# Adjacency product with a residual layer norm: 16 neighbouring rows to a partition, both load queues from the first unit, and a last block in tiles of 128 rows

### Which function is being tuned?

```python
def layernorm(x, eps=1e-05):
    m = jnp.mean(x, axis=-1, keepdims=True)
    v = jnp.var(x, axis=-1, keepdims=True)
    return (x - m) / jnp.sqrt(v + eps)

def reference(x, adj, W, b):
    h = x @ W
    return layernorm(x + (adj @ h + b))
```

### What does the change do?

Four things change.

- Layout: a block's row number is now `16 q + s`. Partition `q` of a quadrant holds 16 neighbouring rows (32 KB apart in HBM) instead of rows 32 apart (1 MB); two neighbouring partitions are 512 KB apart instead of 32 KB. Pieces stay at 2 KB. To make up for it, ScalarE writes the evacuated bank in another order (`by_row`), and `add_x` reads `x_t` in another order.
- Queues: from unit 0 on, SyncE issues quadrants 0 and 1 and ScalarE quadrants 2 and 3. ScalarE's for units 0 and 1 stand ahead of its copies of `x_t`, those for unit 2 between them, and those for units 3 and 4 behind its copies of `h`.
- `rows_ps` has two buffers instead of one.
- The last block is loaded, turned, multiplied, normalised and stored in four tiles of 128 rows. A tile is 4 MB in four lots of 1 MB (one for each `k`), each lot from four transfers of 256 KB. The norm of tile `t` runs while tile `t + 1` comes in, and only the very last lot is turned in two halves. VectorE evacuates the last banks.

```diff
-        adj_v = adj.rearrange("(b s q) (a k w) -> b a k q s w", s=SUB, q=SQ, a=NQ, k=UPB)
+        adj_v = adj.rearrange("(b q s) (a k w) -> b a k q s w", s=SUB, q=SQ, a=NQ, k=UPB)
         out_v = out.rearrange("(b p t) k -> b p t k", b=BLOCKS, t=TILES)
+        out_tile = out.rearrange("(b q t j) k -> b t q j k", b=BLOCKS, q=SQ, t=TILES)[LAST]
+        def by_row(i, subs):
+            return sum_t[:, i, 0:subs * SQ].rearrange("m (q s) -> m s q", s=subs)
...
+        def load_tile(eng, t, quadrants):
+            eng.wait_ge(unit_used, END + t - RING + 1)
+            for k in range(UPB):
                 for a in quadrants:
+                    eng.dma_start(ring[a * SQ:(a + 1) * SQ, (END + t) % RING, k * SPT:(k + 1) * SPT, :],
+                                  adj_v[LAST, a, k][:, t * SPT:(t + 1) * SPT]).then_inc(lot_landed[t][k], 16)
...
             sp.dma_start(x_sb, x.rearrange("(p m) k -> p m k", m=XP)).then_inc(x_landed, 16)
-            for n in range(UNITS):
-                load_unit(sp, n, (0, 2, 1, 3) if n < RING else (0, 1))
-            sp.wait_ge(normed_ready, BLOCKS)
-            sp.dma_start(out_v[LAST], normed[:, LAST % 2, :, :]).then_inc(last_stored, 16)
+            for n in range(END):
+                load_unit(sp, n, (0, 1))
+            for t in range(TILES):
+                load_tile(sp, t, (0, 1))
+            for t in range(TILES):
+                sp.wait_ge(normed_ready, LAST + t + 1)
+                sp.dma_start(out_tile[t], normed[:, LAST % 2, t, :]).then_inc(last_stored, 16)
...
+            load_unit(act, 0, (2, 3))
+            load_unit(act, 1, (2, 3))
             for g in range(GROUPS):
...
                 last.then_inc(x_t_ready, 1)
+                if g == GROUPS - 3:
+                    load_unit(act, 2, (2, 3))
...
+            load_unit(act, 3, (2, 3))
+            load_unit(act, 4, (2, 3))
...
-                nc.scalar.activation(sum_t[:, b % 2, :], acc[b % 2][:, :], ACT.Identity,
-                                     bias=bias_col[:, 0:1]).then_inc(sum_left, 1)
+                nc.scalar.activation(by_row(b % 2, SUB), acc[b % 2][:, :].rearrange("m (s q) -> m s q", q=SQ),
+                                     ACT.Identity, bias=bias_col[:, 0:1]).then_inc(sum_left, 1)
...
+            def multiply_tile(t, k, c):
+                chunk, e = k * CPU + c, c % 2
+                return nc.tensor.matmul(
+                    acc[(LAST + t) % 2][e * F:(e + 1) * F, 0:P], h[:, chunk, :],
+                    ring[:, (END + t) % RING, k * SPT:(k + 1) * SPT, c * SQ:(c + 1) * SQ],
+                    start=(chunk < 2), stop=(chunk >= CHUNKS - 2))
...
+            for t in range(TILES):
+                for k in range(UPB):
+                    dve.wait_ge(lot_landed[t][k], 16 * NQ)
+                    lot = ring[:, (END + t) % RING, k * SPT:(k + 1) * SPT, :]
+                    halves = 2 if (t, k) == (TILES - 1, UPB - 1) else 1
+                    for half in range(halves):
+                        blocks = lot[:, :, half * WIDTH // halves:(half + 1) * WIDTH // halves].rearrange(
+                            "p s (c r) -> p s c r", r=SQ)
+                        nc.vector.transpose(blocks, blocks).then_inc(lot_turned, 1)
+                    if k == 0:
+                        leave(t - 1)
+                    elif k == 2 and t == 0:
+                        row_stats(LAST - 1)
+                        row_moments(LAST - 1)
+                    elif k == 2:
+                        tile_stats(t - 1)
+                    elif k == 3 and t > 0:
+                        tile_scale(t - 1)
+            leave(TILES - 1)
+            tile_stats(TILES - 1)
+            tile_scale(TILES - 1)
```

More of the change, by code:

```diff
@@ L43, in gnn_residual_layernorm @@
     LAST = BLOCKS - 1
-    END = UNITS - 1
+    END = UNITS - UPB
+    SPT = SUB // TILES
     assert XP == 2 * SQ and CHUNKS == XP and SUB * WIDTH >= XP * F
+    assert TILES == UPB and SPT == GPU and TILES * SPT == SUB
     ctx = ExitStack()
@@ L78, in gnn_residual_layernorm @@
         acc = [pb(f"acc{i}", [P, ROWS]) for i in range(2)]
-        rows_ps = pb("rows_ps", [P, TILES, F])
+        rows_ps = [pb(f"rows_ps{i}", [P, TILES, F]) for i in range(2)]
         xt_ps = acc
@@ L87, in gnn_residual_layernorm @@
         unit_landed = [sem(f"unit_landed{i}") for i in range(RING)]
-        lot_landed = [sem(f"lot_landed{i}") for i in range(GPU)]
+        lot_landed = [[sem(f"lot_landed{t}_{k}") for k in range(UPB)] for t in range(TILES)]
         group_turned = sem("group_turned")
         unit_used = sem("unit_used")
+        lot_turned = sem("lot_turned")
+        tile_done = sem("tile_done")
         consts_zeroed = sem("consts_zeroed")
@@ L120, in load_unit @@
                 eng.wait_ge(x_transposed, GROUPS)
-            if n < END:
-                for a in quadrants:
[L123 to L131, removed]
+            for a in quadrants:
+                eng.dma_start(ring[a * SQ:(a + 1) * SQ, n % RING, :, :],
+                              adj_v[b, a, k]).then_inc(unit_landed[n % RING], 16)
+        def load_tile(eng, t, quadrants):
+            eng.wait_ge(unit_used, END + t - RING + 1)
+            for k in range(UPB):
+                for a in quadrants:
+                    eng.dma_start(ring[a * SQ:(a + 1) * SQ, (END + t) % RING, k * SPT:(k + 1) * SPT, :],
+                                  adj_v[LAST, a, k][:, t * SPT:(t + 1) * SPT]).then_inc(lot_landed[t][k], 16)
         @block.sync
@@ L135, in _ @@
             sp.dma_start(x_sb, x.rearrange("(p m) k -> p m k", m=XP)).then_inc(x_landed, 16)
-            for n in range(UNITS):
-                load_unit(sp, n, (0, 2, 1, 3) if n < RING else (0, 1))
-            sp.wait_ge(normed_ready, BLOCKS)
-            sp.dma_start(out_v[LAST], normed[:, LAST % 2, :, :]).then_inc(last_stored, 16)
+            for n in range(END):
[5 more added lines that the diff above has]
+                sp.dma_start(out_tile[t], normed[:, LAST % 2, t, :]).then_inc(last_stored, 16)
             sp.wait_ge(stored[0], BLOCKS // 2 * 16)
             sp.wait_ge(stored[1], (BLOCKS // 2 - 1) * 16)
-            sp.wait_ge(last_stored, 16)
+            sp.wait_ge(last_stored, TILES * 16)
         @block.scalar
@@ L165, in evacuate @@
                 act.wait_ge(unit_used, (b + 1) * UPB)
-                nc.scalar.activation(sum_t[:, b % 2, :], acc[b % 2][:, :], ACT.Identity,
-                                     bias=bias_col[:, 0:1]).then_inc(sum_left, 1)
-            for n in range(RING, UNITS):
+                nc.scalar.activation(by_row(b % 2, SUB), acc[b % 2][:, :].rearrange("m (s q) -> m s q", q=SQ),
+                                     ACT.Identity, bias=bias_col[:, 0:1]).then_inc(sum_left, 1)
+            for n in range(RING, END):
                 load_unit(act, n, (2, 3))
@@ L173, in _ @@
                     evacuate((n - RING + 1) // UPB - 1)
-            evacuate(LAST - 1)
-            evacuate(LAST)
+            load_tile(act, 0, (2, 3))
+            evacuate(LAST - 2)
+            for t in range(1, TILES):
+                load_tile(act, t, (2, 3))
         @block.tensor
@@ L201, in _, with multiply, add_x @@
             pe.wait_ge(h_ready, GROUPS)
-            def multiply(b, k, c, subs):
+            def multiply(b, k, c):
                 chunk, e = k * CPU + c, c % 2
                 return nc.tensor.matmul(
[L206 to L210, removed]
+                    acc[b % 2][e * F:(e + 1) * F, :], h[:, chunk, :],
+                    ring[:, (b * UPB + k) % RING, :, c * SQ:(c + 1) * SQ],
+                    start=(chunk < 2), stop=(chunk >= CHUNKS - 2))
[4 more added lines that the diff above has]
+                    ring[:, (END + t) % RING, k * SPT:(k + 1) * SPT, c * SQ:(c + 1) * SQ],
+                    start=(chunk < 2), stop=(chunk >= CHUNKS - 2))
+            def add_x(bank, subs, b):
                 v = (b % BPQ) * VPB
                 for e in range(2):
-                    at = acc[b % 2][e * F:(e + 1) * F, :].rearrange("k (v e r) -> k e v r", e=2, r=SQ)[:, e]
-                    nc.tensor.matmul(at, ident[:, e * F:(e + 1) * F], x_t[:, v:v + VPB, b // BPQ, :],
+                    at = acc[bank][e * F:(e + 1) * F, 0:len(subs) * SQ].rearrange(
+                        "k (s v e u) -> k e s v u", v=VPB, e=2, u=SQ // SUB)[:, e]
+                    rows = x_t[:, v:v + VPB, b // BPQ, :].rearrange("k v (u s) -> k s v u", s=SUB)
+                    nc.tensor.matmul(at, ident[:, e * F:(e + 1) * F], rows[:, subs.start:subs.stop],
                                      start=False, stop=False)
@@ L220, in to_rows @@
                 pe.wait_ge(sum_left, b + 1)
-                if b > 0:
-                    pe.wait_ge(y_ready, b)
+                if b >= 2:
+                    pe.wait_ge(y_ready, b - 1)
                 for t in range(TILES):
-                    last = nc.tensor.matmul(rows_ps[:, t, :],
+                    last = nc.tensor.matmul(rows_ps[b % 2][:, t, :],
```

(78 more changed lines are left out.)

### Where does the old version spend its time?

How to read it: one execution, slowest core, us unless ns; L and a number is a source line. 1 busy time by engine, 2 the same in 40 slices (tenths; PEclk the granted TensorE clock), 3 DMA queues, 4 the chain that set the end, 5 groups by cost and what they waited for, 6 DMA issues and landing times.

```text
span 817.9 us, 5989 instructions
## 1 busy us (share of the span) xinstructions
PE 578.2 (71%) x2528; PEld 202.4 (25%) x2528; DVE 589.8 (72%) x402; ACT 23.1 (3%) x57; POOL 48.7 (6%) x90
## 2 busy tenths in 40 slices
PE   4740443878688677777786877778777878877775
PEld 4410111222132222222121222222221312222224
DVE  0440444887878887878877897878888787978685
ACT  3200000000000000000000000000000000000000
POOL 0000000010101010100101010101001010101001
PEclk9875766999999999999999999999999999989899
DMA  9999999999999999999999999999999999999970
GB/s 241 216 245 233 243 240 260 306 378 374 376 374 374 371 373 374 375 377 376 377 375 378 376 377 377 375 377 377 378 373 376 372 375 372 374 370 371 334 152 14
DMA packets 136634, 273.06 MB, mean 334 GB/s; under 512 B 4800, under 2 KB 4928, under 8 KB 136480
## 3 DMA queue, kind: packets, MB, share of 16 engines
q1 hardware_dynamic: 73248, 146.94, 57.2%
q10 hardware_dynamic: 62640, 123.77, 44.0%
q0 software_dynamic: 720, 1.97, 0.6%
HBM read 270.57 MB, written 2.10 MB: 333 GB/s over the span
## 4 chain that ended last, share of the span: by engine, by line
DMA 45%; SPq 34%; DVE 16%; PE 4%; issue 0%; DVEq 0%; POOLq 0%; ACT 0%; POOL 0%
DMA ring<-in_adj_dram 45%; SPq L123 34%; DVE ring L286 16%; PE acc L205 3%; PE rows_ps L224 0%; DVEq L270 0%; POOLq L48 0%; DVE stats L266 0%; DVE moments L272 0%; ACT sum_t L166 0%; DVE y L267 0%; DVE normed L255 0%; SPq L135 0%; POOL var_eps L318 0%; DVEq L254 0%
## 5 line engine op out<-in xcount | busy, mean ns | idle before, releaser
L286 DVE STREAM_TRANSPOSE ring<-ring 128x2048 f32<-128x2048 f32 x256 | 571.6, 2282 | 218.0 <-DMA ring<-in_adj_dram 218.0
L205 PE MATMUL acc<-ring,h 128*64 128x512 f32 (+1 forms) x2144 | 523.0, 621 | 222.8 <-DVE ring L286 222.7
L205 PEld LDWEIGHTS acc<-ring,h 128*64 128x64 f32 x2144 | 148.0, 144 | 569.5 <-DVE ring L286 326.4
L318 POOL TENSOR_TENSOR var_eps<-moments,eps 128x4 f32<-128x4 f32 x16 | 3.0, 189 | 757.5 <-DVE moments L272 757.5
L224 PEld LDWEIGHTS rows_ps<-fold,sum_t 128*128 128x128 f32 x128 | 31.1, 327 | 13.2 <-issue 12.2
L224 PE MATMUL rows_ps<-fold,sum_t 128*128 128x64 f32 x128 | 33.3, 403 | 0.8 <-ACT sum_t L166 0.8
L166 ACT ACTIVATE sum_t<-acc,bias_col 128x512 f32<-128x512 f32 x16 | 11.0, 687 | 771.4 <-PE acc L205 577.3
L320 POOL TENSOR_TENSOR rstd<-var_eps,minus_half 128x4 f32<-128x4 f32 x16 | 16.6, 1039 | 1.3
L186 PE MATMUL acc<-ident,ring 128*64 128x128 f32 x128 | 9.2, 304 | 9.3 <-DMA ring<-in_x_dram 9.3
L216 PE MATMUL acc<-x_t,ident 128*64 128x256 f32 x64 | 13.5, 496 | 0.0
L266 DVE BATCH_NORM_STATS2 stats<-rows_ps 128x6 f32<-128x64 f32 x64 | 9.4, 205 | 5.0 <-PE rows_ps L224 5.0
(11 more groups left out here) (16 smaller groups left out, 4.2 us busy)
## 6 DMA issues: line engine op xcount, KB each, us to landing
ring<-in_adj_dram SPq DMA_DIRECT2D x136, 1024.0 KB, 26.6
ring<-in_adj_dram ACTq DMA_DIRECT2D x116, 1024.0 KB, 17.5
ring<-in_x_dram SPq DMA_DIRECT2D x1, 2048.0 KB, 8.4
ring<-in_adj_dram ACTq DMA_DIRECT2D x8, 256.0 KB, 14.7
ring<-in_adj_dram SPq DMA_DIRECT2D x8, 256.0 KB, 17.7
out_dram<-normed POOLq DMA_DIRECT2D x15, 128.0 KB, 5.6
out_dram<-normed SPq DMA_DIRECT2D x1, 128.0 KB, 1.7
w<-in_L_gnn_W_dram ACTq DMA_DIRECT2D x2, 16.0 KB, 8.3
```

The costliest lines, as they stand in the source:

```text
L205: return nc.tensor.matmul(acc[b % 2][e * F:(e + 1) * F, subs.start * SQ:subs.stop * SQ], h[:, chunk, :], ring[:, (b * UPB + k) % RING, sub ...
L286: nc.vector.transpose(blocks, blocks).then_inc(group_turned, 1)
```

### What were the times without the change?

| what | value |
|---|---|
| median of two runs | 821.93 us |
| profiled execution | 820.02 us |
| its span | 817.9 us |
| TensorE busy | 578.2 us (71%) |
| VectorE busy | 589.8 us (72%) |
| DMA engines, packets and bytes | 136634 packets, 273.06 MB |
| mean rate over the span | 334 GB/s |
| granted TensorE clock, mean | 0.912 of full speed |

### What did the forecast say?

The prediction took the kernel to be bound by its `adj` stream: 726 us at 376 GB/s, plus about 2, 4 and 4 us, plus 9 us of tail, gave 745 us span and, with about 4 more, 749 us; range 738 to 780.

### Did it help?

Run time went down by 7.7%.

The kernel after takes 760.31 us, the median of 11 runs (755.79 to 769.70), and the kernel before 825.57 us, the median of 10 (819.85 to 840.19). The ratio is 0.9227 with a 95% interval of 0.918 to 0.9275; it leaves out executions that lie over 1.5% above the fastest of their kernel, so it differs a little from the quotient of the medians. The profiled execution of the kernel after took 755.3 us, with a span of 753.5 us for the 817.9 of before.

The account below looks back on a forecast made before the run.

Parts of the forecast that it names:

- The stream, predicted to end at 736 us: Stream of `adj`: 273.06 MB at 376 GB/s take 726 us, plus about 2 us start, 4 us ScalarE, 4 us `x`.
- ScalarE's queue was expected to run dry for 4 us: Start of the kernel: some 4 us added for ScalarE's queue running dry while it copies `x_t` and `h`.
- The reason given for the two rates: Stream of `adj`: both queues at work reach 376 GB/s, SyncE's queue alone 219 GB/s or a little less.
- The sum: Whole kernel: stream, additions and some 9 us of tail give 745 us span, about 4 more as measured time: 749 us.
- The rival, that the new layout slows HBM down to one queue's rate: Whole stream: rows 1 MB apart across 16 engines give 219 GB/s, kernel about 1265 us; slower by over 2%: chance 0.09.
- The tail: After the last data: 2.2 us turning, 2 us matmuls, then one tile's evacuation, norm and store; some 9 us, today 25.
- only one lot of 1 MB is left: End of the new kernel: one 1 MB lot remains behind the last data, 2.2 us of turning and 2 us of matmuls.
- the last one alone as the prediction read it: End of the kernel before: only the last unit, begun at 788.22 us, was read as unturned, within 25 us of work.
- 4 us from span to time: Whole kernel: about 4 us added to the 745 us of span to get the measured time of 749 us.

### Why was the prediction right, and where it was not?

**Main cause.** The kernel is bound by its stream of `adj`, and the change lets that stream write both halves of SBUF at once from the first unit on. Dividing the first five units between the queues, SyncE writing partitions 0 to 63 and ScalarE 64 to 127, alone took the kernel from 831.11 to 771.07 us; taking that division back out of the kernel after left 821.67 us. And it is the place of writing that counts: with both queues busy all the time, but writing quadrants 0 and 1 together and then 2 and 3, the kernel after took 1204.84 us at 220 GB/s, while writing 0 with 2 and 1 with 3 it runs at 376 GB/s.

**The stream, predicted to end at 736 us, ended at 736 us.** Two errors cancel in this, and that is luck. ScalarE's queue was expected to run dry for 4 us while it copies `x_t` and `h`; it did not, for from 20 to 40 us the stream already ran at 378 GB/s. On the other side 376 GB/s was held only up to 400 us. From 400 to 684 us it was 371 to 374, and with the 256 KB transfers of the last block 349 to 360, which costs some 2 us and 3 us against 376.

**The reason given for the two rates was wrong.** The prediction read the 219 and 376 GB/s of the trace as one queue's rate and two queues' rate. Two queues that both wrote the same 32 partitions reached 224 GB/s (1191.27 us), and a single queue nearly alone reached 402 GB/s when it wrote all 128 partitions, in the load of `x` (in pieces of 16 KB, not of 2 KB). With the columns read together exchanged and the places of writing kept, the rate stayed at 366 GB/s; with the places of writing exchanged and the reading kept, it fell to 226. The sum survived because the change carries the division that had already run at 376 GB/s, SyncE on partitions 0 to 63 and ScalarE on 64 to 127, to the start; the prediction did not ask for that side by side, so this part of it is luck.

The trace of the kernel before held the answer. Its DMA view from 41 to 60 us, in bins of 0.475 us, and then the view of its queues from 53 to 60 us (packets, MB, share of 16 engines):

```profile
GB/s 216 242 224 241 203 207 207 207 203 207 207 211 224 259 241 349 371 358 379 366 362 379 367 341 276 216 207 207 207 207 207 207 207 203 207 207 207 207 203 207
```

```profile
DMA packets 724, 1.44 MB, mean 206 GB/s; under 512 B 20, under 2 KB 20, under 8 KB 724
...
q1 hardware_dynamic: 366, 0.74, 54.6%
q10 hardware_dynamic: 358, 0.70, 51.8%
```

From 53 to 60 us both queues are at work, and the rate is one queue's. SyncE had moved 11.6 MB by 53 us: the 2.1 MB of `x` and a little over nine transfers of 1.05 million bytes, in the order 0, 2, 1, 3. So it was on quadrant 2, while ScalarE was on 2 and 3, both on partitions 64 to 127. From 48 to 52 us, when SyncE was on quadrant 0 and ScalarE on 2, the two moved 341 to 379 GB/s.

Nor is it neighbours as such that are slow. In the kernel with the new layout alone SyncE had moved 56.04 MB by 309.5 us (`x` and 51.4 transfers) and ScalarE 36.41 MB (34.7 transfers), so SyncE was on quadrant 1 and ScalarE on quadrant 2, neighbours on the two sides of partition 64; by the same count the pairs 1 with 2 and 0 with 3 fill about three quarters of its steady stretch, which ran at 370 to 379 GB/s.

The Trainium skill says in SBUF — State Buffer, section "Door 1: The DMA port swizzle", that partitions 0 to 31 and 0 to 63 reach the same 8 of 16 ports, good for about 218 GB/s, and that 64 to 127 reach the other 8. The traces agree: 219 GB/s for one quadrant, 220 for two neighbours, 376 for one in each half. The Trainium skill also says, on the same page SBUF — State Buffer in the section "Can I just issue two DMAs to hit both halves?", that two transfers at partitions 0 and 64 bring only 6% over one. Here two queues that are kept supplied, one on each side, bring 72% (376 over 219), and the measurement decides.

**The rival, that the new layout slows HBM down to one queue's rate and the kernel to 1265 us, did not come.** With the layout alone the kernel took 831.3 us for 831.11, a ratio of 1.0028 (0.9976 to 1.008). The layout even helps together with the queues: with the old layout and the new division the stream began at 345 GB/s and ended near 752 us, with both it began at 378 and ended at 736. The early stretches of the two differ in the layout alone, so these early GB/s are its share; the prediction took 376 for granted. This rests on one trace with the old layout; two more with the new one ran at 371 and 370 GB/s there (in one ScalarE evacuates block 13 before it issues the first tile's loads, in the other the columns of `adj` that quadrants 1 and 2 read are exchanged). The 16 us between the two ends are too much, as the first execution was the slowest of its kernel and the second the fastest of its own: by the medians, 771.07 and 760.31, the layout and the tiled last block together are worth 11 us. Why the old layout is slower when the queues run in step was not tried.

**The tail was mis-sized: 9 us predicted, 17.5 us measured.** The failed step is "only one lot of 1 MB is left". What it priced was right: from the turning of the last lot (744.72 us) to the end took 8.8 us. But VectorE was not that far. When the last data landed, near 736 us, VectorE had all four lots of the last tile still to turn, as its timeline of the kernel after shows (start us, us, engine, line, operation, tiles, count, and the idle time before it):

```profile
688.23 0.63 DVE L316 BATCH_NORM_STATS2 stats<-rows_ps 128x6 f32<-128x64 f32 x4 [5.36 <-PE rows_ps L256]
...
702.76 2.27 DVE L380 STREAM_TRANSPOSE ring<-ring 128x2048 f32<-128x2048 f32 x1
...
736.66 2.30 DVE L380 STREAM_TRANSPOSE ring<-ring 128x2048 f32<-128x2048 f32 x1
...
744.72 2.36 DVE L380 STREAM_TRANSPOSE ring<-ring 128x1024 f32<-128x1024 f32 x2
...
750.87 0.25 DVE L357 TENSOR_SCALAR normed<-centred,rstd 128x64 f32<-128x64 f32 x1 [0.68 <-POOL rstd L430]
```

The trace before showed such a backlog. At 788.22 us VectorE still had eight steps ahead of it, two units and not the last one alone as the prediction read it, and the last five of them, 10.98 us from 796.25 us on, followed the end of the data near 795. It was 23 us that stood behind the last data there, not 25.

Of the 8.5 us too few, about 5 are ScalarE's: it evacuated block 13 only after 16.3 us of issuing the first tile's loads, and VectorE waited 5.36 us for it. With the evacuation put first, the tail was 12.5 us. The other 3.5 us are argued from the rows, and no run removed them. VectorE turns the last whole unit in 8.9 us after it has landed, while the first lots of the tiles come in behind it. A tile is 10.4 us of work (726.26 to 736.66 is one tile's round) against 11.7 to 12 us of transfer (4.19 MB at 360 to 349 GB/s), but the first one takes about 13 us, as it holds the evacuation and the statistics of block 14; so only a part of the 8.9 us is won back. With the evacuation put first the last lot was still turned late, 3.7 us after its stream had ended near 744 us:

```profile
747.70 2.36 DVE L380 STREAM_TRANSPOSE ring<-ring 128x1024 f32<-128x1024 f32 x2
```

What the second buffer of `rows_ps` is worth was not run alone.

**The sum.** 736 + 9 = 745 us of span was predicted, 736 + 17.5 = 753.5 was measured. The prediction added 4 us from span to time, for 749; the profiled execution took 1.8 us more than its span, 755.3 us, and was the shortest of all, and the median of 760.31 us lies 5 us above it. As a gain, 73 us were predicted and 65 measured (825.57 to 760.31), and what is missing is about what the tail was too long by.

### What carries over to other kernels?

When a busy DMA system moves little more than half of what it moves elsewhere in the same trace, look at which partitions the transfers in flight write, before counting queues: here two transfers in flight gave 376 GB/s when one wrote below partition 64 and one above, and 220 GB/s when both wrote on the same side. A kernel that loads quadrant by quadrant should keep its two queues on opposite sides from the first transfer to the last. And an engine that issues into a full queue is blocked: what another engine waits for belongs ahead of its loads, not behind them (about 5 us here).

### What was not expected of the hardware?

- The rate depends on the side of partition 64 that is written. Two neighbouring quadrants on one side share that side's rate (220 GB/s), whatever is read (226 GB/s with the other reading).
- With the queues alone, rows 1 MB apart in a partition and both queues in step, the stream ran at 345 GB/s and rose to 370 over about 240 us. With rows 32 KB apart it had 370 to 378 from the start, though the layout made no difference while one queue led the other.
- With the rate halved the DMA engines' busy share was as high as ever: 1.07 at 219 GB/s and 1.05 at 376, in two stretches of the kernel before. Busy engines are not moving engines.
- Evacuating the bank with a stride of 64 bytes between neighbours took ScalarE 1150 ns instead of 687.
